# Gate of the first expert tile, slot order and last attention tiles rearranged in a fused attention and MoE kernel

## The edit

SyncE now waits, for the first expert tile, until the rows of 12 token tiles have been sent, and `need_i` is computed from the counts of the last group instead of the one before it. In the loop over groups, DVE reads the ranks and places the rows of a group ahead of its copy of the scores, and TensorE waits for the read of the ranks before the score matmuls that write `ps[2]`. `SEND_FROM` goes from 11 to 10, so GpSimd sends tile 0 one step earlier. Around the last attention tiles, routing of the third group moves ahead on DVE, TensorE and ScalarE, and GpSimd sends tiles 8 and 9 between the last calls of `scale`.

```diff
@@ -353,7 +353,8 @@
                 sp.dma_start(xs_t[0:TC, :, :], tile_of(row)).then_inc(in_xs, 16)
 
 
-            sp.wait_ge(rows_sent[0], SENT[0])
+            for n in range(2):
+                sp.wait_ge(rows_sent[n], SENT[n])
             sp.wait_ge(rows_there, 1)
             sp.wait_ge(rows_there, sp.value_load(need_i[0:1, 0:1], min_val=1, max_val=2))
             sp.sem_inc(sp_go, 1)
@@ -539,20 +540,21 @@
             with pool.Fori(GT // 2 + 1, SEND_FROM // 2) as m:
                 for u in range(2):
                     attend(2 * m + u, u)
-            for t in range(SEND_FROM - 1, NT):
+            for t in range(SEND_FROM, NT):
                 attend(t, t % 2)
                 if t >= SEND_FROM:
                     send(t - SEND_FROM)
 
             subtract(NT - 1, 1)
             scale(NT - 4, 0)
-            send(GT + 1)
-            scale(NT - 3, 1)
             send(GT + 2)
             send(GT + 3)
+            scale(NT - 3, 1)
+            send(2 * GT)
             scale(NT - 2, 0)
+            send(2 * GT + 1)
             scale(NT - 1, 1)
-            for t in range(2 * GT, NT):
+            for t in range(2 * GT + 2, NT):
                 send(t)
             for n, count in enumerate(SENT):
                 pool.wait_ge(rows_sent[n], count)
@@ -724,7 +726,7 @@
                     exps(NT - 1, 1)
                     route_t(t - 2, t % 2)
                     copy_rows(t - 2, t % 2)
-            chances(NG - 2)
+                    chances(NG - 2)
             out_t(NT - 1, 1)
             for t in range(NT - GT + 1, NT):
                 if t >= NT - 2:
@@ -911,13 +913,17 @@
                           rhs=cum[:, :].unsqueeze(1).to_broadcast([P, GT, NE]),
                           start=False, stop=True, skip_group_check=True).then_inc(rank_ps, 1)
 
-            def scores(t, u, b):
+            def scores(t, u, b, ranked=None):
                 pe.wait_ge(now_done, t + 1)
                 cut = S_HEADS * KP
                 for c in range(KC):
                     k0 = b * (KC * HC * KP) + c * HC * KP
                     pe.matmul(ps[c][:, 0:cut], lhsT=q_now[:, u, c, :], rhs=kbd[:, bass.ds(k0, cut)],
                               start=True, stop=True)
+                if ranked is not None:
+                    pe.wait_ge(rank_read, ranked)
+                for c in range(KC):
+                    k0 = b * (KC * HC * KP) + c * HC * KP
                     n = HC * KP - cut
                     mm = pe.matmul(ps[2][:, c * n:(c + 1) * n], lhsT=q_now[:, u, c, :],
                                    rhs=kbd[:, bass.ds(k0 + cut, n)], start=True, stop=True)
@@ -965,9 +971,7 @@
                         pe.wait_ge(lg_copied, g - 1)
                     logits(t - 5, 1 - u, (r - 5) % GT)
                 if has(t, 0):
-                    if r == 3 and has(t, 2 * GT):
-                        pe.wait_ge(rank_read, g - 1)
-                    scores(t, u, b_scores)
+                    scores(t, u, b_scores, g - 1 if r == 2 and has(t, 2 * GT) else None)
                 if has(t, 4):
                     route_t(t - 4, u)
                 if has(t, 3):
@@ -1021,10 +1025,10 @@
                 project_o(t - 1, 1 - t % 2)
                 if t == NT - 2:
                     route_t(t - 2, t % 2)
+                    pe.wait_ge(s_copied, NT)
+                    ranks(NG - 2)
             pe.wait_ge(lg_copied, NG - 1)
             logits(NT - GT, 0, 0)
-            pe.wait_ge(s_copied, NT)
-            ranks(NG - 2)
             out_t(NT - 1, 1)
             pe.wait_ge(x2_done, NT - 1)
             project_o(NT - 1, 1)
@@ -1346,10 +1350,11 @@
 
             def attend(t, g, r):
                 u = r % 2
+                if r == 2 and has(t, 2 * GT):
+                    read_ranks(g - 2)
+                    place_rows(g - 2)
                 if has(t, 0):
                     masked(t, u)
-                if r == 2 and has(t, 2 * GT):
-                    read_ranks(g - 2)
                 if r == 0 and has(t, 2 * GT):
                     take_logits(g - 2)
                 if has(t, 0):
@@ -1360,8 +1365,6 @@
                     residual(t - 3, 1 - u)
                 if r == 0 and has(t, 2 * GT):
                     choose(g - 2)
-                if r == 2 and has(t, 2 * GT):
-                    place_rows(g - 2)
 
             def first_lo(k):
                 dve.wait_ge(split_hi, 2 * k + 2)
@@ -1382,23 +1385,24 @@
                 for r in range(GT):
                     attend(g * GT + r, g, r)
 
+            take_logits(NG - 2)
+            choose(NG - 2)
             out_n(NT - 2, 0)
             residual(NT - 3, 1)
-            take_logits(NG - 2)
-            choose(NG - 2)
+            read_ranks(NG - 2)
+            place_rows(NG - 2)
             out_n(NT - 1, 1)
             residual(NT - 2, 0)
-            read_ranks(NG - 2)
-            place_rows(NG - 2)
-
-
-            step(dve.tensor_scalar(need[:, :], rank[:, 0, 0:1], float(TR), -1.0, ALU.is_ge, ALU.mult))
-            settle()
-            dve.tensor_scalar(need_i[:, :], need[:, :], 2.0, None, ALU.add).then_inc(rows_there, 1)
+
+
             residual(NT - 1, 1)
             take_logits(NG - 1)
             choose(NG - 1)
             read_ranks(NG - 1)
+            dve.wait_ge(rank_read, NG)
+            step(dve.tensor_scalar(need[:, :], rank[:, 0, 0:1], float(TR), -1.0, ALU.is_ge, ALU.mult))
+            settle()
+            dve.tensor_scalar(need_i[:, :], need[:, :], 2.0, None, ALU.add).then_inc(rows_there, 1)
             dve.wait_ge(rank_ps, NG + 1)
             place_rows(NG - 1)
 
@@ -1530,7 +1534,7 @@
 DVE_GBO = 51
 ROUTE_STEPS = 11
 SLOT_STEPS = 8
-SEND_FROM = 11
+SEND_FROM = 10
 
 
 def kernel(**inputs):
```

## What the kernel has to compute

```python
x = x + tanh(g_xattn) * attention(layernorm(x), ctx, ctx)      # softmax over 77 keys, output projection
x_flat = layernorm(x)                                          # [2048, 256]
logits = x_flat @ gate_w.T                                     # [2048, 8]
top_v, top_i = top_k(logits, 2)
probs = softmax(top_v)
for e in range(8):
    hidden = silu(x_flat @ wg[e].T) * (x_flat @ wu[e].T)       # [2048, 1024]
    out += combine[e][:, None] * (hidden @ wd[e].T)            # combine: probs where e was chosen, else 0
x = x + tanh(g_ffn) * out
```

## The kernel as it stood

| | before |
|---|---|
| measured time, median of 3 runs | 550.04 us (547.04 to 550.37) |
| time of the profiled execution | 550.13 us |
| its span in the profile | 548.5 us |
| TensorE (PE) matmul busy | 480.8 us (88%) |
| VectorE (DVE) busy | 326.4 us (59%) |
| ScalarE (ACT) busy | 264.1 us (48%) |
| GpSimd (POOL) busy | 209.2 us (38%) |
| scatter of rows (L485, POOL), 32 issues | 31.5 us busy, 986 ns each |

### Profiler output for the unedited kernel

The page is one execution under the profiler, slowest core; times in us unless marked ns, Lnnn a source line. Parts: engine busy times, 40 slices in busy tenths (PEclk is TensorE's granted clock), DMA queues, the critical chain, the costliest instruction groups (busy, mean ns, idle before and its releaser), DMA issues.

```text
span 548.5 us, 10825 instructions
## 1 busy us (share of the span) xinstructions
PE 480.8 (88%) x3439; PEld 447.3 (82%) x3440; DVE 326.4 (59%) x813; ACT 264.1 (48%) x583; POOL 209.2 (38%) x207
## 2 busy tenths in 40 slices
PE   1898988899996029999999999999999999999970
PEld 0466877678785029999999999999999999999970
DVE  4794776877766316647647548548548548454440
ACT  3535854556655016437437437447447346343430
POOL 6486665558775722030330330331231231232033
PEclk9999999999999558999999999999999999999995
DMA  8930000017103327623623623523523520220121
GB/s 272 352 92 0 1 1 1 2 59 289 39 30 128 110 71 223 230 22 101 191 23 100 194 23 108 180 29 104 181 39 116 160 44 3 39 44 6 34 23 15
DMA packets 18977, 50.45 MB, mean 92 GB/s; under 512 B 3520, under 2 KB 11584, under 8 KB 15616
## 3 DMA queue, kind: packets, MB, share of 16 engines
q1 hardware_dynamic: 8288, 19.87, 10.9%
q10 hardware_dynamic: 3168, 19.82, 10.6%
q0 software_dynamic: 7488, 10.35, 9.9%
HBM read 33.94 MB, written 16.62 MB: 92 GB/s over the span
## 4 chain that ended last, share of the span: by engine, by line
PE 72%; POOL 9%; DVE 7%; issue 7%; DMA 2%; ACT 2%; DVEq 0%; POOLq 0%; ACTq 0%; SPq 0%
PE ps L1064 38%; PE ps L1074 18%; PE ps L951 4%; POOL xs L485 3%; PE ps L919 2%; PE ps L1087 2%; POOL rstd L494 2%; PE ps L1052 2%; PE ps L871 1%; PE ps L935 1%; POOL p_sb L471 1%; PE ps L830 1%; POOL x_all L517 1%; PE ps L890 1%; DMA x_all<-in_x 1%
## 5 line engine op out<-in xcount | busy, mean ns | idle before, releaser
L1064 PE MATMUL ps<-xt,w_hi 128*128 128x288 f32 x1024 | 200.2, 300 | 0.5 <-DVE xt L1414 0.5
L569 POOL DMA_INDIRECT out<-y,idx x48 | 74.9, 1560 | 247.2 <-DVE y L1466 239.3
L1064 PEld LDWEIGHTS ps<-xt,w_hi 128*128 128x128 f32 x1024 | 157.4, 191 | 0.8 <-issue 0.8
L1074 PE MATMUL ps<-ht,w_hi 128*128 128x288 f32 x512 | 120.1, 295 | 0.8 <-DVE ht L1452 0.8
L1064 PE MATMUL ps<-xt,w_lo 128*128 128x288 f32 x512 | 110.5, 297 | 0.0
L1447 DVE TENSOR_TENSOR hid<-sg,ps 128x288 f32<-128x288 f32 x128 | 57.9, 452 | 71.1 <-ACT sg L743 70.8
L743 ACT ACTIVATE sg<-ps 128x288 f32<-128x288 f32 x128 | 52.8, 412 | 94.4 <-PE ps L1064 94.3
L1074 PEld LDWEIGHTS ps<-ht,w_hi 128*128 128x128 f32 x512 | 88.5, 188 | 1.0 <-DVE ht L1452 1.0
L1064 PEld LDWEIGHTS ps<-xt,w_lo 128*128 128x128 f32 x512 | 83.0, 191 | 0.0
L1452 DVE TENSOR_TENSOR ht<-hid,ht 128x288 fp32r<-128x288 f32 x128 | 58.4, 456 | 39.0 <-ACT ht L747 36.9
L747 ACT CAST ht<-hid 128x288 fp32r<-128x288 f32 x128 | 55.5, 434 | 41.9 <-DVE hid L1447 41.9
(11 more groups left out here) (154 smaller groups left out, 606.8 us busy)
## 6 DMA issues: line engine op xcount, KB each, us to landing
w_raw<-in_wg_t ACTq DMA_DIRECT2D x6, 1024.0 KB, 4.8
w_raw<-in_wu_t ACTq DMA_DIRECT2D x6, 1024.0 KB, 4.9
w_raw<-in_wd_t ACTq DMA_DIRECT2D x6, 1024.0 KB, 5.0
xs_t<-xs SPq DMA_DIRECT2D x17, 297.0 KB, 3.0
xs<-pad_rows SPq DMA_DIRECT2D x12, 297.0 KB, 8.4
x_all<-in_x SPq DMA_DIRECT2D x4, 512.0 KB, 6.9
w_raw<-in_wg_t SPq DMA_DIRECT2D x2, 1024.0 KB, 6.5
w_raw<-in_wu_t SPq DMA_DIRECT2D x2, 1024.0 KB, 8.9
```

What stands on the lines that cost most here:

```text
L569: pool.indirect_dma_start(out_rows, bass.IndirectOffsetOnAxis(ap=idx[0:TC, c:c + 1], axis=0), y[0:TC, c, :], None, bounds_check=NTOK - 1, ...
L1064: mm = pe.matmul(ps[2 * (i % 2) + m][:, 0:TR], lhsT=w[:, m, k * FI + i * P:k * FI + (i + 1) * P], rhs=xt[:, part, k, :], start=(k == 0 and ...
L1074: mm = pe.matmul(ps[4 + c][:, 0:TR], lhsT=w[:, 2, j * D + c * P:j * D + (c + 1) * P], rhs=ht[:, part, j, :], start=(j == 0 and part == 0 a ...
```

## Measured

Faster: a run takes 2.4% less time than it did.

After the change the kernel takes 536.32 us (median of 4 runs, 534.72 to 538.13) where the kernel before takes 550.2 us beside it; the ratio is 0.9761, with a 95% interval of 0.9731 to 0.9792. It is 13.9 us faster. Executions of one kernel differ by up to 3.5 us, so small differences between medians of few runs mean little.

A forecast was written before the change was run, and what follows sets the result against it. GpSimd's 16 remaining scatters were taken to bound the stretch, holding the first expert load while TensorE idled 19.64 us; starting TensorE 13.5 us earlier gave 550.0 - 13.5 = 536.5, near 537 us, range 533.5 to 542 us.

The forecast's parts named there:

- the main mechanism: Start of the expert stage: the first load no longer waits for all 16 remaining scatters, so TensorE starts 13.5 to 14 us earlier.
- the gate opens, since expert 0 has 288 rows in three quarters of the tokens: First expert load: expert 0 needs 288 rows in twelve tiles; an equal share would be 384, so the gate should open.
- that case: Strongest way to no gain: under 288 rows, load waits for all, sends delay last tile; near 549 us; within 1%: 0.05.
- four scatters remain ahead of the load, issued from 177.3 to 181.1 us and landed at 183.5 us: GpSimd's queue before the first load: only tiles 10 and 11 remain ahead, the last landing 2.43 us after its issue.
- the ranks of the last group are read at 182.22 us, two DVE steps and a register load cost 2 us more, and the load starts near 185.2 us: The need_i condition on the first load: ranks at 182.22 us, 2 us allowed without a pricing row, load near 185.2 us.
- the second load waits for all rows, about 194 us: Second expert load: all rows there about 194 us, in time since TensorE wants it some 18 us after its start.
- the 5 us of twelve scatters in a row: Forecast with all rows waited for: rival that earlier scatters and routing alone start the load near 194 us, time 545 or less.
- the clock costs the same again, 8 us at half speed after TensorE resumes: TensorE after the gap: half speed until 8 us after it resumes, the same cost expected as before the change.
- the reordered loop steps are worth under 1 us either way: Loop over groups: the reordered steps were forecast to change the time by under 1 us either way.

## Looking back

### Why the prediction was right, and where it was off

The kernel took 536.3 us where 537 us was forecast (ratio 0.9761, 0.9731 to 0.9792), because the main mechanism held. TensorE is busy from the first expert rows to the end, with waits of under 1 us each, and the time from its first transpose to the end is 346.6 us before and 346.5 us after. So the gain is the shift of the first load, from 198.98 to 185.03 us, 13.95 us.

**The cause.** The first load waited for all 32 scatters; the last 16 were issued in a row, one every 1.27 us. It now waits for the rows of twelve token tiles and a count that says that they hold expert 0's first 288 rows. With every new order kept and the wait for all rows put back the kernel took 547.9 us; with the gate alone in the old kernel it took 539.5 us. The gate is thus worth 10.6 of the 13.9 us by itself by the medians, and 8.8 of 14.1 us by the one profiled execution of each kernel. The rest needs GpSimd to send tiles 8 and 9 between its last scale calls, in time in which it had waited for DVE: with only those two sends put back behind the scale calls the kernel took 540.1 us, and with only the reordered loop put back 537.1 us, which cannot be told from the whole change. These sends also need the earlier routing: the slots of tiles 8 to 11 were ready at 174.0 us before the change and at 168.5 us after it.

**Step: the gate opens, since expert 0 has 288 rows in three quarters of the tokens.** Right. The load starts at 185.03 us and the last scatter is issued at 194.96 us. Had it stayed shut, the kernel would have taken the 547.9 us that it took with the wait for all rows; the forecast named 549 us for that case.

**Step: four scatters remain ahead of the load, issued from 177.3 to 181.1 us and landed at 183.5 us.** Right: they were issued from 177.39 to 181.27 us. A scatter took 2.43 to 2.46 us from the start of its issue to its landing in the chains. The Trainium skill (DMA: Bandwidth & Descriptors, "Anatomy of one DMA — SWDGE (gpsimd) path") gives a fixed cost of about 2 us for a DMA issued from GpSimd, most of it the receipt of the write. The chain's 2.4 us is of that order; 0.96 us of it is GpSimd's issue, and no row shows how the other 1.5 us divide.

**Step: the ranks of the last group are read at 182.22 us, two DVE steps and a register load cost 2 us more, and the load starts near 185.2 us.** The start was right within 0.2 us, and that was luck. The two terms add up to 184.2 us and not to 185.2 us, and both were off. The ranks were read at 183.46 us, 1.24 us later: the last tile's scale came 0.52 us later behind the sends, and TensorE's clock had fallen to half speed before its last transposes and gate logits, which took 0.69 and 1.02 us where they took 0.44 and 0.61 us before. From there to the load it took 1.57 us, where the forecast allowed 2 us and its start of the load implies 3 us. So the load is now held by `need_i` (ready near 184.03 us) and not by the rows, which should have landed near 183.7 us (181.27 + 2.43, an estimate). With the two that close, still earlier sends alone would bring little; this was not tried.

**Step: the second load waits for all rows, about 194 us.** Missed by 3.4 us. The forecast let the last twelve scatters run back to back. After the first four GpSimd waited 3.87 us for the slots of the last group, the last scatter was issued at 194.96 us, and it landed near 197.4 us (194.96 + 2.43, an estimate). It cost nothing here, since TensorE wanted the second tile's rows only at 206.83 us. Where all rows were waited for, the same wait was on the path, and it is why the new orders alone brought 2.1 us and not the 5 us of twelve scatters in a row.

**Step: the clock costs the same again, 8 us at half speed after TensorE resumes.** Missed by a little. Full speed came back 7.9 us after the resume before (201.93 to about 209.8 us) and 5.6 us after it (187.99 to about 193.6 us). At half speed 2.3 us less are worth about 1.1 us. A new gap of 0.66 us of TensorE, in which its sequencer reads two registers, took more than half of that back, and the remaining 0.4 us are not traced: the time from TensorE's resumption to the end is only 0.1 us shorter.

**Step: the reordered loop steps are worth under 1 us either way.** Not contradicted. With the old loop put back the load started 1.1 us later, and the medians are 0.8 us apart, which the spread of the runs does not tell from nothing.

### What to carry to other kernels

A stage that starts behind a queue of transfers should wait for those that its first tile needs, with a count on the device that says whether they are enough; here that was worth 10.6 of 13.9 us, and the ordering of the queue only the rest. Before reordering one engine, look for its idle time just ahead of the queue: here GpSimd had 4.5 us of it once the slots came early, and the sends of two tiles moved into it counted. Where the load still waited for all rows, the same early sends mostly ended in a wait of 3.9 us for the last slots. When two conditions hold a start, name both with their times: removing one shows at most the distance to the other.

### What the runs showed of the hardware

The granted clock fell and rose at different points of the same code. It fell near 179 us before and near 176.5 us after, though TensorE was about as busy in the stretch ahead (3.96 and 4.28 us of the 6 us from 170 to 176 us). After TensorE resumed, full speed came 7.9 us later before the change and 5.6 us later after it. It came 7.5 us later with the old loop put back (188.97 to about 196.5 us), 7.3 us with the gate alone in the old kernel, 7.2 us with the wait for all rows and 4.8 us with the two early sends put back. TensorE's idle time before the resumption does not order these: it was 19.6 us for the 7.9 us, 10.0 us for the 7.3 us, 9.4 us for the 4.8 us and 4.5 us for the 5.6 us. The Trainium skill (TensorE: Matmul & The Clock Gate, Part 1) says that the window in which the chip looks at TensorE's activity runs freely, so that the point of change varies, by 500 ns to either side. That it varies agrees with these runs, but here it lay 3.1 us apart (4.8 to 7.9 us), over different kernels with one profile each, and no run separates the cause.

Reading a value from SBUF into a register takes SyncE time, and this time counts when the read stands behind the last wait. With the gate alone in the old kernel the value was ready at 183.8 us, but SyncE read it only after its wait for the rows: they landed at 189.0 us, the chain has 0.70 and 0.18 us of the register load (L359), and the load started at 190.19 us.

TensorE had a gap of 0.66 us at the end of the first expert tile. It was 0.80 us with the old loop put back and 1.04 us with the two early sends put back; the kernel before, the gate alone and the wait for all rows do not have it. In the chain of the kernel after:

```profile
208.94 1.59 PE ps L1078 x12
210.53 0.66 issue
211.20 1.85 PE ps L1068 x12
```

"Issue" means that TensorE waited for nothing that the profile shows. It stands where the loop over expert 0's further tiles begins. There TensorE's sequencer reads two values from SBUF into registers (`n_i` and `base_i`). After the change these reads took 0.61 and 1.09 us, and the sequencer's work on them ended near 211.1 us, just before the next matmul at 211.20 us. Together the two reads took:

| kernel | the two register reads | gap |
|---|---|---|
| before | 0.81 us | none |
| wait for all rows put back | 0.82 us | none |
| gate alone | 1.01 us | none |
| after | 1.70 us | 0.66 us |
| old loop put back | 1.84 us | 0.80 us |
| early sends put back | 2.11 us | 1.04 us |

The gap is the length of the two reads less about 1.05 us, in which TensorE still had matmuls to do. So a gap under "issue" at a loop can be a register read. During the reads the DMA engines' busy share was 0.59 before and 0.64 with the wait for all rows, and 1.00 to 1.03 in the other four. A busy DMA may lengthen such a read, but the gate alone (share 1.03, reads of 1.01 us) shows that it need not; why they grew stays open.
